# Mixture-of-experts rounds of a graph kernel: fourteen rounds of two 64-lane units against twelve, the last four with 32-lane units

### Which function is being tuned?

```python
x = x + graph(_layernorm(x))            # x@wc + mean over edges of (x@wn)[dst] + bias, 41250 edges
xt = _layernorm(x)
probs = softmax(xt @ Wr + br)           # 8 experts
G, idx = max(probs), argmax(probs)
h1 = relu(einsum('nh,ehf->nef', xt, W1) + b1)     # W1: 8 x 512 x 512
eo = einsum('nef,efh->neh', h1, W2) + b2          # W2: 8 x 512 x 512
x = x + G[:, None] * eo[n, idx[n]]                # only the chosen expert is needed
```

### Which lines change?

The units behind the first six are cut to 32 lanes. Rounds 3 to 7 take two units of 64 lanes (2 x 32 of one expert) as before; rounds 8 to 11 take one unit of 64 lanes (upper half) and two of 32 (lower half). With the input's bounds the sizes are K1 = 6, TWO = 5, RB = 8, ONE = 4, R = 12, UN = 28 units (28 before as well). In rounds 8 to 11 every contraction step is four products of 32 lanes, three of them from copied weights, so that a third copy area (`w1t`, `w2t`) and two more copies a round on VectorE are needed; the ReLU takes three pieces of each 128 columns. The last round's two down copies go to the areas of the up copies. The placement chain on VectorE gets a second address (64-lane and 32-lane places), the node products go in two passes (64 lanes, then 32), the gate products stand behind up 3, and `xs_norm(3)` stands ahead of the operation that prepares them.

```diff
-UNITS = (N - NEXP) // U + NEXP
-R = -(-UNITS // 2)
-UN = 2 * R
-SLOTS = R * P
...
+REST = (N - K1 * U - NEXP) // QU + NEXP
+ONE = NEXP // 2
+TWO = -(-(REST - NEXP - 2 * ONE) // 4)
+RB = R1 + TWO
+R = RB + ONE
+AU = 2 * TWO + ONE
+B0 = K1 + AU
+UN = B0 + 2 * ONE
+SLOTS = R * P
...
+        def units_of(j):
+
+            return (2 * j, 2 * j + 1) if j < RB else (B0 + 2 * (j - RB), j + RB, B0 + 2 * (j - RB) + 1)
...
+                    lanes = ((0, U), (U, P)) if j < RB else ((0, QU), (U, P), (QU, U))
                     for c in range(c0, c1):
-                        for h in range(2):
-                            at = c * P + h * U
-                            last = nc.scalar.activation(hT_of(j)[:, at:at + U], bankC[:, at:at + U], ACT.Relu,
-                                                        bias=b1T[:, bass.ds(own[h] * KC + c, 1)])
+                        for h, (a, b) in enumerate(lanes):
+                            last = nc.scalar.activation(hT_of(j)[:, c * P + a:c * P + b], bankC[:, c * P + a:c * P + b],
+                                                        ACT.Relu, bias=b1T[:, bass.ds(own[h] * KC + c, 1)])
...
-                    e = dve.value_load(exp_i[0:1, 2 * j + 1:2 * j + 2], min_val=0, max_val=NEXP - 1)
+                    own = [expert_of(u) for u in units_of(j)[1:]]
                     wait_for(dve, s("y_done"), j)
-                    V.tensor_copy(w2s, w2_sb[:, bass.ds(e * (KC * H), KC * H)]).then_inc(s("w2s_ready"), 1)
+                    V.tensor_copy(w2s, w2_sb[:, bass.ds(own[0] * W, W)]).then_inc(s("w2s_ready"), 1)
+                    if j >= RB:
+                        V.tensor_copy(w2t, w2_sb[:, bass.ds(own[1] * W, W)]).then_inc(s("w2t_ready"), 1)
+
+                def w1t_copy(j):
+
+                    e = expert_of(units_of(j)[2])
+                    dve.wait_ge(s("h_done"), j)
+                    dve.wait_ge(s("y_ready"), RB - 2)
+                    V.tensor_copy(w1t, w1_sb[:, bass.ds(e * W, W)]).then_inc(s("w1t_ready"), 1)
+
+                def last_w2():
+
+                    own = [expert_of(u) for u in units_of(R - 1)[1:]]
+                    dve.wait_ge(s("h_done"), R)
+                    V.tensor_copy(w1s, w2_sb[:, bass.ds(own[0] * W, W)]).then_inc(s("w2s_ready"), 1)
+                    V.tensor_copy(w1t, w2_sb[:, bass.ds(own[1] * W, W)]).then_inc(s("w2t_ready"), 1)
...
-                tiled = ch.mark(V.tensor_scalar(tiles_i[:, :], bankA[2][:, 0:NEXP], U / 2 - 0.5, 1.0 / U, ALU.add, ALU.mult))
+                counted = ch.mark(V.tensor_scalar(tiles_i[:, :], bankA[2][:, 0:NEXP], QU / 2 - 0.5, 1.0 / QU, ALU.add, ALU.mult))
                 ranked = rank_of(FIRST, NT)
+                ch.need(counted)
+                lefts = ch.mark(V.scalar_tensor_tensor(left[:, :], taken[:, :], -2.0, tiles_i[:, :], ALU.mult, ALU.add))
+                ch.need(ranked)
+                tiled = tile_of(FIRST, NT)
+                tile_32(FIRST, NT)
+                ch.need(lefts)
+                paired = ch.mark(V.tensor_scalar(pairs_i[:, :], left[:, :], 0.5, 0.5, ALU.subtract, ALU.mult))
+                each = [P, NEXP, NEXP]
+                V.tensor_tensor(before[:, 2, :, :], tri8, left[:, :].unsqueeze(1).broadcast_to(each), ALU.mult)
                 ch.need(tiled)
-                lefts = ch.mark(V.tensor_tensor(left[:, :], tiles_i[:, :], taken[:, :], ALU.subtract))
-                ch.need(ranked)
-                placed = tile_of(FIRST, NT)
-                ch.need(lefts)
-                counted = ch.mark(V.tensor_tensor(before[:, 0, :, :], tri8,
-                                                  left[:, :].unsqueeze(1).broadcast_to([P, NEXP, NEXP]), ALU.mult))
-                ch.need(placed)
                 laned = lane_of(FIRST, NT)
-                ch.need(counted)
-                started = ch.mark(V.tensor_reduce(first_slot[:, :], before[:, 0, :, :], AX, ALU.add))
+                unpushed = ch.mark(V.tensor_copy(unit_f[:, FIRST:], rank_tile[:, FIRST:]))
+                ch.need(paired)
+                for a, tri in enumerate((tri8, tri9)):
+                    passed = ch.mark(V.tensor_tensor(before[:, a, :, :], tri, pairs_i[:, :].unsqueeze(1).broadcast_to(each),
+                                                     ALU.mult))
                 ch.need(laned)
                 lane_hots(FIRST, NT).then_inc(s("lanes_ready"), 1)
-                ch.need(started)
-                ch.link(V.scalar_tensor_tensor(firsts[:, 0, :], first_slot[:, :], float(K1), taken[:, :], ALU.add,
+                ch.need(passed)
+                ch.link(V.tensor_reduce(starts[:, :, :], before[:, :, :, :], AX, ALU.add))
+                capped = ch.mark(V.tensor_scalar(starts[:, 0:2, :], starts[:, 0:2, :], float(AU), None, ALU.min))
+                followed = ch.mark(V.tensor_tensor(b_from[:, :], taken_b[:, :], starts[:, 2, :], ALU.add))
+                ch.need(capped)
+                shifts = ch.mark(V.scalar_tensor_tensor(places[:, 0, :], starts[:, 0, :], float(K1), taken[:, :], ALU.add,
+                                                        ALU.subtract))
+                ch.need(followed)
+                V.scalar_tensor_tensor(places[:, 2, :], starts[:, 1, :], -2.0, b_from[:, :], ALU.mult, ALU.add)
+                ch.need(shifts)
+                ch.link(V.scalar_tensor_tensor(places[:, 1, :], starts[:, 1, :], float(K1), places[:, 0, :], ALU.add,
                                                ALU.subtract))
-                ch.link(V.tensor_tensor(place[:, :, :], hot[:, :, :], firsts[:, 0, :].unsqueeze(1).broadcast_to(full), ALU.mult))
-                ch.link(V.tensor_reduce(slot_tile[:, :], place[:, :, :], AX, ALU.add))
-                ch.link(V.tensor_tensor(slot_tile[:, FIRST:], slot_tile[:, FIRST:], rank_tile[:, FIRST:], ALU.add))
-                ch.link(V.tensor_tensor(slot_tile[:, 0:FIRST], slot_tile[:, 0:FIRST], unit_f[:, 0:FIRST], ALU.add))
-                sh = [P, NT, 2, R - R1]
-                ch.link(V.tensor_tensor(tile_hot[:, :, :, R1:], unit_halves[:, :, R1:].unsqueeze(1).broadcast_to(sh),
-                                        slot_tile[:, :].unsqueeze(2).unsqueeze(3).broadcast_to(sh), ALU.is_equal))
-                V.tensor_tensor(sent_node[:, :, :, R1:], tile_hot[:, :, :, R1:],
-                                pay[:, :, 0].unsqueeze(2).unsqueeze(3).broadcast_to(sh), ALU.mult).then_inc(s("sent_ready"), 1)
+                ft = [P, NT, 3, NEXP]
+                ch.link(V.tensor_tensor(held_late[:, :, :, :], hot[:, :, :].unsqueeze(2).broadcast_to(ft),
+                                        places[:, :, :].unsqueeze(1).broadcast_to(ft), ALU.mult))
+                dve.wait_ge(s("lanes_ready"), 3)
+                lanes_32(FIRST, NT).then_inc(s("lanes_ready"), 1)
+                ch.link(V.tensor_reduce(placed[:, :, :], held_late[:, :, :, :], AX, ALU.add))
+                ch.need(unpushed)
+                V.tensor_tensor(in_b[:, :], rank_tile[:, :], placed[:, :, 1], ALU.is_ge)
+                V.tensor_tensor(in_a[:, :], rank_tile[:, :], placed[:, :, 1], ALU.is_lt)
+                V.tensor_tensor(at_a[:, :], unit_f[:, :], placed[:, :, 0], ALU.add)
+                found = ch.mark(V.tensor_tensor(at_b[:, :], rank_32[:, :], placed[:, :, 2], ALU.add))
+                ch.need(found)
+                V.scalar_tensor_tensor(at_a[:, :], in_b[:, :], float(2 * UN), at_a[:, :], ALU.mult, ALU.add)
+                ch.link(V.scalar_tensor_tensor(at_b[:, :], in_a[:, :], float(2 * UN), at_b[:, :], ALU.mult, ALU.add))
+                ch.link(V.tensor_tensor(slot_tile[:, :], at_a[:, :], at_b[:, :], ALU.min))
+                sh = [P, NT, UN - K1]
+                ch.link(V.tensor_tensor(tile_hot[:, :, K1:], unit_order[:, K1:].unsqueeze(1).broadcast_to(sh),
...
+                xs_norm(3)
                 sh = [P, NT, NPAY - 1, UN]
                 V.tensor_tensor(sent[:, :, :, :],
-                                tile_hot[:, :, :, :].rearrange("p i h j -> p i (h j)").unsqueeze(2).broadcast_to(sh),
+                                tile_hot[:, :, :].unsqueeze(2).broadcast_to(sh),
                                 pay[:, :, 1:NPAY].unsqueeze(3).broadcast_to(sh), ALU.mult).then_inc(s("sent_ready"), 1)
-                xs_norm(3)
+                dve.wait_ge(s("experts_ready"), 2)
+                w2_copy(2)
+                xs_norm(4)
+                h_evac(3)
...
+                    if j == 0:
+                        xs_norm(R1 + 2)
 
                 for j in range(R1, R):
-                    h_evac(j)
-                    if j + 2 < R:
+                    if j > R1:
+                        h_evac(j)
+                    if j == R - 1:
+                        last_w2()
+                    if RB <= j + 1 < R:
+                        w1t_copy(j + 1)
+                    if R1 + 2 < j + 2 < R:
                         xs_norm(j + 2)
                     add_b2(j - 1)
-                    if j == R - 1:
-                        last_w2()
```

(168 more changed lines are left out.)

63 lines of the change are left out of this document (23 added, 40 removed).

### What did one profiled run look like?

How to read it: one execution, slowest core, us unless ns; L and a number is a source line. 1 busy time by engine, 2 the same in 40 slices (tenths; PEclk the granted TensorE clock), 3 DMA queues, 4 the chain that set the end, 5 groups by cost and what they waited for, 6 DMA issues and landing times.

```text
span 321.8 us, 7386 instructions
## 1 busy us (share of the span) xinstructions
PE 310.0 (96%) x2009; PEld 171.8 (53%) x2010; DVE 218.6 (68%) x823; ACT 200.5 (62%) x547; POOL 68.2 (21%) x67
## 2 busy tenths in 40 slices
PE   7999999999999999989999999999999999999992
PEld 3556666665665765677777773433333333333330
DVE  4999999999989995165646777366855444444441
ACT  3988797797797797744345445595455555555520
POOL 1120000000000000860000012007586444333312
PEclk9999999999999999999999999999999999999997
DMA  7950089600000000096042058805455223111200
GB/s 223 342 171 0 2 288 390 235 0 0 0 0 0 0 1 2 2 343 245 35 151 81 33 165 237 318 3 163 134 168 149 89 85 99 55 65 51 65 21 7
DMA packets 16922, 35.54 MB, mean 110 GB/s; under 512 B 1798, under 2 KB 2602, under 8 KB 16894
## 3 DMA queue, kind: packets, MB, share of 16 engines
q1 hardware_dynamic: 11694, 21.77, 19.4%
q0 software_dynamic: 3616, 10.61, 11.0%
q10 hardware_dynamic: 1584, 2.84, 2.4%
HBM read 30.01 MB, written 6.30 MB: 113 GB/s over the span
## 4 chain that ended last, share of the span: by engine, by line
PE 79%; DVE 6%; issue 2%; DMA 1%; POOL 0%; ACT 0%; POOLq 0%; DVEq 0%; ACTq 0%
PE bankB L1607 14%; PE bankA L1488 14%; PE bankA L1607 14%; PE bankA L1425 9%; PE bankB L1450 8%; PE bankC L1469 8%; DVE ring L915 3%; PE bankC L1645 3%; PE bankT L1598 2%; PE bankT L1515 1%; PE bankR L1408 1%; PE bankR L1523 1%; DMA mid<-node_rows,node_i 1%; PE bankA L1719 1%; DVE ring L913 1%
## 5 line engine op out<-in xcount | busy, mean ns | idle before, releaser
L915 DVE TENSOR_SCALAR ring<-tabs,lists 128x280 bf16<-128x280 f16 x330 | 79.2, 284 | 1.1
L602 ACT ACTIVATE ring<-tabs,lane_half 128x128 bf16<-128x128 f16 x208 | 65.8, 395 | 0.1
L1488 PE MATMUL bankA<-beta,lhs 128*128 128x512 f32 x200 | 54.0, 409 | 0.0
L1425 PE MATMUL bankA<-ring 128*128 128x280 bf16 (+27 forms) x603 | 46.3, 228 | 0.4 <-DVE ring L915 0.3
L1609 PE MATMUL bankA<-w2x,part 128*64 128x512 f32 x96 | 43.4, 593 | 0.0
L1607 PE MATMUL bankA<-w2x,part 128*64 x96 | 43.4, 593 | 0.0
L1425 PEld LDWEIGHTS bankA<-ring 128*128 128x128 bf16 x603 | 40.2, 97 | 3.6 <-DVE ring L915 0.9
L1488 PEld LDWEIGHTS bankA<-beta,lhs 128*128 128x128 f32 x200 | 35.4, 189 | 6.6 <-issue 0.2
L753 ACT COPY w2x<-w_sb 128x2048 f32 x13 | 24.8, 1907 | 21.0 <-PE bankB L1609 16.0
L1450 PE MATMUL bankB<-w_graph,xT 128*128 128x512 f32 x80 | 37.0, 605 | 0.0
L744 ACT ACTIVATE part<-bankC,b1T 128x64 f32<-128x64 f32 x96 | 21.2, 328 | 25.3 <-PE bankC L1645 24.4
(11 more groups left out here) (234 smaller groups left out, 480.7 us busy)
## 6 DMA issues: line engine op xcount, KB each, us to landing
w_sb<-in_L_ffn_W SPq DMA_DIRECT2D x8, 1024.0 KB, 9.8
w2x<-in_L_ffn_W SPq DMA_DIRECT2D x8, 1024.0 KB, 11.9
node_rows<-w2x ACTq DMA_DIRECT2D x10, 257.0 KB, 3.3
w2x<-in_x SPq DMA_DIRECT2D x9, 256.0 KB, 7.9
w_graph<-in_L_gnn_wn SPq DMA_DIRECT2D x4, 256.0 KB, 4.8
w_graph<-in_L_gnn_wc SPq DMA_DIRECT2D x1, 1024.0 KB, 7.7
tabs<-tables POOLq DMA_DIRECT2D x1, 380.0 KB, 6.7
bias_b<-in_L_gnn_bias POOLq DMA_DIRECT2D x1, 256.0 KB, 5.0
```

Of the source, the lines that this page charges most:

```text
L602: last = nc.scalar.activation(ring[:, r, 0:P], iota16[:, 0:P], ACT.Sign, scale=-1.0, bias=lane_half[:, bass.ds(i * TPC + r, 1)])
L915: last = V.tensor_scalar(ring[:, r, P:OH], iota16[:, :], key[:, bass.ds(i * TPC + r, 1)], 1.0 if r in on_act else 2.0, ALU.is_equal, ALU.mult)
L1425: last = mm(bankA[q][:, col:col + n], ring[:, r, 0:P], ring[:, r, P + k0:P + k0 + n], start=start, stop=True, skip_group_check=True)
L1488: last = mm(bankA[par][:, :], lhs[:, par, d, :], beta[:, a, d, :], start=(d, a) == first, stop=True, skip_group_check=True)
```

### What were the times without the change?

| | us |
|---|---|
| time, median of 3 runs (lowest, highest) | 324.37 (324.08, 324.46) |
| the profiled execution's own time | 323.75 |
| its span | 321.8 |
| TensorE busy | 310.0 (96%) |
| VectorE busy | 218.6 (68%) |
| ScalarE busy | 200.5 (62%) |
| GpSimd busy | 68.2 (21%) |
| TensorE in the chain that ended last | 79% of the span |
| TensorE busy, 245 to 260 us | 15.00 of 15 |
| VectorE busy, 245 to 260 us | 6.56 of 15 |
| ScalarE busy, 245 to 260 us | 7.44 of 15 |

### What was expected?

The prediction took TensorE to set the time in the expert stage. Its sum was 324.4 - 16.1 + 1.3 = 309.6 us, with the likeliest case put slightly above at 309.8 us, range 308 to 314.

### Did it help?

Change in run time: -4.7%.

The kernel after takes 308.93 us (308.77 to 309.45) beside 324.23 us (323.73 to 324.46) for the kernel before in the same comparison: a ratio of 0.953, 95% interval 0.9518 to 0.9543, 15.3 us less. The profiled execution took 308.78 us; its span is 306.9 us, 14.9 us shorter.

A forecast was written before the change was run, and what follows sets the result against it.

The forecast's parts named there:

- two rounds of 8.04 us lie on the path: Expert stage on TensorE: the change removes two of fourteen rounds, both on the path that sets the time, -16.1 us.
- four 32-lane products share a step: Last rounds on TensorE: four 32-lane products run together as two 64-lane ones do, so a round keeps 8.04 us.
- the prediction's way to slower: Last four rounds: only two of four 32-lane products run at once, 27.9 us more, about 337.5 us; chance of slower 0.06.
- The stop per step by late weight loads: TensorE's steps: a small stop in each because weights are loaded late, up to 5 us, widening the range upwards.
- small costs, 1.3 us in all: Added to the time: waiting 0.3 us, more node and gate products about 0.7 us, later experts and gathers 0.3 us.
- 0.3 foreseen: Slot products on TensorE: perhaps 0.3 us of waiting for VectorE's placement chain once its 1.9 us of slack are used up.
- 2 foreseen: VectorE's placement chain: some ten more small operations, an estimated 2 us.
- 0.7 were foreseen: TensorE: more node and gate products, about 0.7 us.
- The 0.3 us for later experts and gathers: Experts and gathers come later, adding 0.3 us to the time.
- VectorE has room: Last rounds: VectorE, 6.56 us busy of 15, can take two more copies of 1.23 us a round.

### Why was the prediction right?

**The main cause.** The kernel became faster because two of fourteen expert rounds are gone from TensorE, which is busy without a gap there, and because four 32-lane products run side by side in the time of two 64-lane ones. Leaving two rounds out of the kernel before took it from 324.43 to 308.18 us (16.25 us, of which 0.2 are a routing that places fewer units). The kernel after takes 308.93 us (15.3 us under its own 324.23), so the 32-lane scheme costs about 1.0 us by the measured times; the traces, read from the router to the last step, give 1.7 us beside the kernel with two rounds left out.

**The forecast that two rounds of 8.04 us lie on the path** (-16.1 us) was right: the rounds left out alone gave 16.25.

**The forecast that four 32-lane products share a step,** read from the router's eight short matmuls that all start within 0.2 us, was right and carried everything. The reading was sound: in the trace of the kernel before four of them start by 204.52 us and the other four between 204.60 and 204.68, where two at a time would have needed until 204.82. In the kernel after, the steps, each of four quarters (products of 32 lanes), start 0.43 us apart. With a wait that keeps two quarters from running beside the other two, a step of two takes the same 0.43 us and the kernel takes 342.8 us; the prediction's way to slower had 337.5 us without such waits. With two of the four quarters left out the time stays at 308.7 us. So a step of 512 columns lasted 0.43 us with two quarters and with four. The Trainium skill, TensorEngine Tiling (Array Packing), section Tiling Modes, lists four tiles of 128 rows by 32 columns and says that different tiles can load weights and multiply in parallel; these runs agree.

**The stop per step by late weight loads,** which widened the range to 314 us, did not come: the steps inside a product are 0.43 us apart, as before.

**The forecast of small costs, 1.3 us in all,** was near, with other parts. The slot products wait for the longer placement chain and start 0.37 us later (0.3 foreseen); the chain grew by 2.1 us, from 213.60 to 215.99 less the 0.29 us by which everything is later (2 foreseen). The doubled slot products take 0.74 instead of 0.32 us, and the gate products hold TensorE for 1.05 us (227.40 to 228.45) instead of 0.43: together 1.0 us more, where 0.7 were foreseen. The 0.3 us for later experts and gathers did not come as such. Up 3, the first product that needs them, starts only 0.16 us late, though the product behind the slot products is 0.79 us late, for two reasons. The gate products no longer stand ahead of it, so that from the turn of its rows to up 3 it takes 1.52 us and not 1.92. And the stop ahead of that turn is 0.2 us shorter: round 3's rows are now normalized ahead of the 1.03 us operation on VectorE that prepares the gates, and no longer behind it.

**Luck in the number.** Counted from the router to the last step, the costs are 1.5 us in the trace of the kernel after, 0.2 more than the sum had. That 308.93 us still lies under the forecast of 309.8 comes from elsewhere: 0.2 us had been put on top of the sum of 309.6, the kernel before took 324.2 us in this comparison and not 324.4, and the end behind the last GpSimd operation, which lasts between 3.6 and 5.1 us over the traces, was 0.65 us shorter in the profiled execution of the kernel after.

**What the prediction had not in its sum:** the rounds with 32 lanes cost about 0.3 us. Half of it is seen where 64-lane products follow 32-lane ones: the first 64-lane step starts 0.54 us after the last 32-lane step (268.94 to 269.48) and the next 0.48 us later, not 0.43 each, and that round takes 8.18 us; the next, all of 32 lanes, 8.03. The kernel before shows nearly the same two distances where TensorE goes over from matmuls with 128 columns of weights to matmuls with 64, and 0.43 us from one product to the next where the width stays (251.38 to 251.81). TensorE in the kernel before, behind a turn:

```profile
255.83 0.60 PE L1598 MATMUL bankT<-tabs,xn 128*128 128x128 f32 x4
256.36 0.64 PE L1607 MATMUL bankB<-w_sb,xT 128*64 x1
256.84 0.59 PE L1607 MATMUL bankB<-w_sb,xT 128*64 x1
```

The first round with 32 lanes has one such change more than the others. The Trainium skill, TensorEngine Tiling (Array Packing), section Tiling Modes, says that a change of tiling mode drains TensorE; these stops agree with it, though no run here shows what TensorE does in them.

The other half lies between the last up product and the down product behind it. VectorE's second weight copy ends there at 293.09, and the down product starts 0.26 us later, 0.61 us after the last step of the up product (292.74) instead of 0.43. In the kernel with one more copy a down product also starts 0.26 us behind its copy. So this 0.2 us is VectorE's. VectorE and TensorE in the kernel after:

```profile
291.86 1.23 DVE L1212 COPY mid<-w2x 128x2048 f32 x1
...
293.35 0.61 PE L1712 MATMUL bankA<-w2x,part 128*32 x1
```

**The forecast that VectorE has room,** drawn from 6.56 us busy of 15 in the kernel before, was right only by a little. Its busy time of 11.4 us of 15 in the last rounds of the kernel after suggests 3.6 us to spare. One more copy of 1.23 us in each of three rounds cost 3.2 us in all: what counts is the time between the end of the copies and the down product, about 0.3 us too long in the first two of these rounds and nothing in the third.

**Gates behind up 3** was worth at most 0.6 us. With the gate products ahead of up 3 again the kernel took 309.40 us, a difference in ratio of 0.0016 with overlapping intervals. In the trace its last step comes 0.6 us later, half of it by a stop of 0.33 us a round later, when VectorE's chain of results reaches the next weight copy too late.

### What carries over to other kernels?

When a product is narrow in its weights' columns, look in the trace for another narrow one that is already issued in four parts: the distance of its starts tells whether four quarters run side by side. If they do, groups can be cut to 32 lanes to save padding, for the price of the copies and the placement work. Price such a saving by leaving the rounds out of the old kernel: that gives the bound and leaves the scheme's own cost as the difference. Compare the two kernels from a common event to the last product as well, because the end of a kernel can differ by more than the cost that is sought. Read an engine's room at the place where its result is waited for, not from its busy share.

### What did the runs show of the hardware?

In one run the lower pair's eight steps of a product were issued ahead of the upper pair's; by the trace the upper pair started at 267.68 us beside the lower pair's fifth step, ahead of the lower pair's sixth (268.10). That kernel took 315.7 us, where keeping the pairs apart by a wait took 342.8 us. So the order of issue alone does not tell whether products run side by side.

Where the width of the weights on TensorE changed, about 0.15 us went: the first step behind it started 0.53 or 0.54 us after the last one and the next 0.46 to 0.48 us later, where steps of one width stand 0.43 us apart (in the kernel before at 255.83 to 256.84 us, in the kernel after at 265.38 to 266.37 and at 268.94 to 269.96).
